# Expert blocks in a mixture-of-experts and attention kernel: requests placed ahead, one ranking pass for three batches, a new order of steps

**Profiler page.** How to read it: one execution, slowest core, us unless ns; L and a number is a source line. 1 busy time by engine, 2 the same in 40 slices (tenths; PEclk the granted TensorE clock), 3 DMA queues, 4 the chain that set the end, 5 groups by cost and what they waited for, 6 DMA issues and landing times.

```text
span 721.0 us, 8437 instructions
## 1 busy us (share of the span) xinstructions
PE 557.5 (77%) x2805; PEld 436.4 (61%) x2805; DVE 254.5 (35%) x726; ACT 211.4 (29%) x488; POOL 210.4 (29%) x318
## 2 busy tenths in 40 slices
PE   7988989966768765957689478958679756689993
PEld 6978978855656433424345344645369755579883
...
GB/s 284 416 185 30 45 49 54 143 91 65 91 95 55 44 22 9 0 29 1 0 1 8 22 1 1 8 22 26 25 23 92 150 95 96 92 58 45 59 41 19
DMA packets 54369, 46.74 MB, mean 65 GB/s; under 512 B 4739, under 2 KB 47796, under 8 KB 53686
## 3 DMA queue, kind: packets, MB, share of 16 engines
...
...
## 4 chain that ended last, share of the span: by engine, by line
PE 45%; POOL 17%; issue 12%; DVE 12%; DMA 7%; SPq 3%; ACT 2%; POOLq 0%; DVEq 0%; ACTq 0%
PE psA L685 13%; PE psB L701 12%; POOL got L1352 6%; DMA xsb<-sorted 6%; POOL sorted L1337 5%; PE psC L813 5%; PE psC L661 2%; PE psA L605 1%; PE psA L743 1%; DVE km L1215 1%; POOL kt L1414 1%; SPq L568 1%; PE psC L795 1%; DVE ysb L1133 1%; PE psC L774 1%
## 5 line engine op out<-in xcount | busy, mean ns | idle before, releaser
L1352 POOL DMA_INDIRECT got<-sorted,slots x48 | 47.2, 984 | 205.3 <-DMA sorted<-ysb 190.3
L882 ACT ACTIVATE R<-psA,cols 128x256 f32<-128x256 f32 x192 | 75.3, 475 | 102.8 <-PE psA L685 102.8
L701 PE MATMUL psB<-W,R 128*128 128x128 f32 x768 | 98.9, 284 | 2.5 <-DVE yd L1142 2.5
L701 PEld LDWEIGHTS psB<-W,R 128*128 128x128 f32 x768 | 96.5, 200 | 5.1 <-issue 3.2
L661 PE MATMUL psC<-ident,xsb 128*128 128x128 f32 x76 | 18.5, 335 | 63.3 <-DMA xsb<-sorted 62.4
L685 PE MATMUL psA<-xsT,wr 128*128 128x256 f32 x176 | 66.4, 545 | 0.0
L1133 DVE TENSOR_TENSOR ysb<-psB,b2r 128x256 f32<-128x256 f32 x22 | 9.3, 425 | 159.4 <-PE psB L701 159.4
L685 PE MATMUL psA<-xTd,W 128*128 128x256 f32 x256 | 64.5, 398 | 0.0
L701 PEld LDWEIGHTS psB<-wr,R 128*128 128x128 f32 x352 | 57.4, 247 | 3.1 <-issue 0.2
L1337 POOL DMA_INDIRECT sorted<-tokr,slots x48 | 47.9, 998 | 37.1 <-issue 13.0
L701 PE MATMUL psB<-wr,R 128*128 128x128 f32 x352 | 55.6, 325 | 0.0
...
## 6 DMA issues: line engine op xcount, KB each, us to landing
...
sorted<-tokr,slots POOLq DMA_INDIRECT x48, 2.2
```

Source lines behind the costliest of these rows:

```text
L701: last = nc.tensor.matmul(bank(g)[:, t * P:(t + 1) * P], hid[:, g % 2, c * ROWS + t * P:c * ROWS + (t + 1) * P], w[:, c, :], start=(c == 0 ...
L882: last = nc.scalar.activation(hid[:, g % 2, cs], ps(st)[:, cs], ACT.Gelu, bias=bias)
L1352: nc.gpsimd.indirect_dma_start(out=got[:, c % 2, k, t, :], out_offset=None, in_=xs[:, :], in_offset=bass.IndirectOffsetOnAxis(ap=slots[:, ...
```

**Old kernel.**

- median of three runs: 719.03 us
- profiled execution, its own time: 722.77 us
- its span: 721.0 us
- PE busy: 557.5 us (77%)
- VectorE, ScalarE, GpSimd busy: 254.5, 211.4, 210.4 us
- mean granted TensorE clock: 0.814
- DMA: 46.74 MB, mean 65 GB/s
- chain that ended last: PE 45%, POOL 17%, issue 12%, DVE 12%, DMA 7%, ACT 2%

**Task.**

```
x: 4 batches x 512 tokens x 128, float32; 8 experts, F = 512, top 2
def moe(x):                       # the same weights both times
    logits = (x @ gate_w + gate_b) / 0.9
    probs  = softmax over the two largest logits of a token
    h      = gelu(x @ w1[e] + b1[e]);  y = h @ w2[e] + b2[e]
    return layernorm(sum over e of probs[e] * y[e]) * ln_g + ln_b
def attention(x):                 # linear, 16 heads of 64
    qm, km = elu(q) + 1, elu(k) + 1
    kv = km^T v;  z = 1 / (qm . sum(km) + 1e-6)
    return (qm kv z) @ wo + bo
x = x + 0.5 * moe(layernorm(x))   # FFN1
x = x + attention(layernorm(x))
x = x + 0.5 * moe(layernorm(x))   # FFN2
```

**Patch.** The load step of a block is cut into `regs` (both registers, read once and kept for the store), `ldx` (rows), `ldw1` and `ldw2` (weights, the latter with the bias). Weights and bias have semaphores of their own, and rows wait no more for a weight slot. In FFN1 the three routed batches are ranked and placed in one pass (`GROUPS`), with sums over tiles on VectorE in place of chains of small matmuls. Normalised tokens of FFN1 lie in `xn`, so no two batches share a buffer; the transposed ones share one buffer `xTr` in place of two. A gather can be cut in parts. The list of steps, generated from loops before, is a literal string in another order.

```
+GROUPS = {(FFN1, 0): 1, (FFN1, 1): 3, **{(FFN2, n): 1 for n in range(NB)}}
-            if k + 2 in blocks:
-                t.append(("ld", r, k + 2 - first))
-            if k + 1 in blocks:
-                t.append(("tin", r, k + 1 - first, "C"))
-            t.append(("up", r, k))
-            t.extend(between.get(k, ()))
-            if k:
-                t.append(("down", r, k - 1))
-                if k - 1 in blocks:
-                    t.append(("st", r, k - 1 - first))
+ORDER = """
...
+down.0.6 up.0.8 ldx.0.1 down.0.7 up.0.9 down.0.8 up.0.10 down.0.9 gain up.0.11 down.0.10 up.0.12 plan.0.C down.0.11
+up.0.13 down.0.12 ldx.0.2 ldx.0.3 up.0.14 down.0.13 tin.0.0.C up.0.15 ldx.0.4 st.0.0 ldx.0.5 regs.0.8 st.0.1 ldx.0.6
+sc.0.1 down.0.14 regs.0.9 sc.0.2 sc.0.3 st.0.2 tin.0.1.C up.0.16 down.0.15 tin.0.2.C up.0.17 down.0.16 tin.0.3.C
...
+down.0.24 tin.0.11.C st.0.9 ldw2.0.12 ldx.0.14 stats.1.0.0.4 up.0.26 ldw1.0.13 down.0.25 tin.0.12.C regs.0.17 up.0.27
+down.0.26 st.0.10 wsplit.1 ldw2.0.13 ldx.0.15 tin.0.13.C up.0.28 ldw1.0.14 down.0.27 tin.0.14.C up.0.29 down.0.28
...
+K.3.3 denz.2 kv.3.0 kv.3.1 norm.2.1.0.4 tr.2.1.0.4.A Kf.3.2 Kf.3.3 lg.2.1.A glog.2.1 z.2.0 z.2.1
...
 @@ SyncE @@
+                elif kind == "regs":
+                    sp.wait_ge(plan_ready, half_of(r) + 1)
+                    first_of[r, i] = sp.value_load(plan[0:1, 0, i - FIXED:i - FIXED + 1], min_val=0, max_val=SORTED_ROWS - ROWS)
+                    expert_reg[r, i] = sp.value_load(plan[0:1, 1, i - FIXED:i - FIXED + 1], min_val=0, max_val=E - 1)
-                elif kind == "ld":
+                elif kind == "ldx":
                     wait_scatters(sp, 3 * (half_of(r) + 1))
                     if b >= XS_SLOTS:
                         sp.wait_ge(xsT_ready, b - XS_SLOTS + 1)
-                        if o >= WR_SLOTS:
-                            sp.wait_ge(b_free, before + 1)
-                        first = sp.value_load(plan[0:1, 0, i - FIXED:i - FIXED + 1], min_val=0, max_val=SORTED_ROWS - ROWS)
...
+                elif kind == "ldw1":
+                    if o >= WR_SLOTS:
+                        wait_full(sp, ("up", *over_unit(o - WR_SLOTS)))
+                    sp.dma_start(wr[:, o % WR_SLOTS, 0, :], ...).then_inc(w1_loaded[o % WR_SLOTS], 16)
+                elif kind == "ldw2":
+                    if o >= WR_SLOTS:
+                        sp.wait_ge(b_free, unit_no(*over_unit(o - WR_SLOTS)) + 1)
+                    sp.dma_start(wr[:, o % WR_SLOTS, 1, :]..., ...).then_inc(w2_loaded[o % WR_SLOTS], 16)
+                    sp.dma_start(b2r[:, o % WR_SLOTS, :], ...).then_inc(b2r_loaded[o % WR_SLOTS], 16)
 @@ TensorE, pos @@
-                    nc.tensor.matmul(o, below[:, :], M[:, :, :].rearrange("p t e -> p (t e)"), start=True, stop=False)
-                    for t in range(ST):
-                        nc.tensor.matmul(o[:, t * E:(t + 1) * E], ones[:, :], carry[:, :], start=False, stop=False)
-                    for t in range(1, ST):
-                        for u in range(t):
-                            last = nc.tensor.matmul(o[:, t * E:(t + 1) * E], ones[:, :], M[:, u, :], ...)
+                    nc.tensor.matmul(o, below[:, :], v["M"].rearrange("p t e -> p (t e)"), start=True, stop=False)
+                    nc.tensor.matmul(o, ones[:, :], v["sum"][:, 1, :, :].rearrange("p t e -> p (t e)"), start=False, stop=True)\
+                        .then_inc(full[ring], 1)
```

More of the change, by code:

```diff
@@ L53 @@
 YS_SLOTS = 3
[L55 to L90, removed]
@@ L93, in timeline @@
-def timeline():
[L95 to L116, removed]
-            if k + 2 in blocks:
-                t.append(("ld", r, k + 2 - first))
-            if k + 1 in blocks:
-                t.append(("tin", r, k + 1 - first, "C"))
-            t.append(("up", r, k))
-            t.extend(between.get(k, ()))
-            if k:
-                t.append(("down", r, k - 1))
-                if k - 1 in blocks:
-                    t.append(("st", r, k - 1 - first))
[L127 to L190, removed]
@@ new lines @@
+tin.0.15.C up.0.30 down.0.29 tin.0.16.C gat.0.1.0.2 wvT.A up.0.31 down.0.30 VW.0.A norm.1.0.0.4 tin.0.17.C up.0.32
+down.0.31 VW.1.A ldw1.0.17 st.0.14 tin.0.18.C up.0.33 down.0.32 up.0.34 ldw2.0.17 ldw1.0.18 xT.0.C down.0.33 down.0.34
+st.0.15 K.0.0 K.0.1 K.0.2 ldw2.0.18 Kf.0.0 Kf.0.1 K.0.3 gat.0.1.2.4 Kf.0.2 Kf.0.3 kv.0.0 kv.0.1 st.0.16 Q.0.0 Qf.0.0
+st.0.17 st.0.18 comb.0.1 ostats.0.1.0.4 kvout.0 fin.0.1.0.4 kv.0.2 kv.0.3 Q.0.1 Qf.0.1 ksum.0 stats.1.1.0.4 Q.0.2
+Qf.0.2 Q.0.3 Qf.0.3 G.0 norm.1.1.0.4 den.0 denz.0 xT.1.A z.0.0 z.0.1 z.0.2 out.0.0 z.0.3 gat.0.2.0.4 gat.0.3.0.4
@@ new lines @@
+comb.0.2 ostats.0.2.0.4 K.1.0 out.0.1 out.0.2 K.1.1 K.1.2 kv.1.0 Kf.1.0 xsh.0.2 fin.0.2.0.4 out.0.3 Kf.1.1 outc.0
+K.1.3 kv.1.1 stats.1.2.0.4 Kf.1.2 Q.1.0 Kf.1.3 Qf.1.0 Q.1.1 kv.1.2 Q.1.2 norm.1.2.0.4 Qf.1.1 oT.0 stats.2.0.0.4 kv.1.3
+Qf.1.2 xT.2.A Q.1.3 ksum.1 K.2.0 K.2.1 Qf.1.3 Kf.2.0 Kf.2.1 den.1 denz.1 kvout.1 K.2.2 Kf.2.2 norm.2.0.0.4 kv.2.0
+K.2.3 kv.2.1 Kf.2.3 G.1 comb.0.3 tr.2.0.0.4.A lg.2.0.A glog.2.0 z.1.0 z.1.1 Q.2.0 Q.2.1 rank.2.0 kv.2.2 out.1.0 z.1.2
+z.1.3 ostats.0.3.0.4 Qf.2.0 out.1.1 out.1.2 pos.2.0.A probs.2.0 xsh.0.3 Q.2.2 fin.0.3.0.4 Qf.2.1 stats.1.3.0.4 Qf.2.2
@@ new lines @@
+kv.2.3 ksum.2 out.1.3 oT.1 outc.1 sc.2.0 norm.1.3.0.4 kvout.2 Q.2.3 Qf.2.3 xT.3.A G.2 K.3.0 K.3.1 stats.2.1.0.4 Kf.3.0
+den.2 Kf.3.1 K.3.2 K.3.3 denz.2 kv.3.0 kv.3.1 norm.2.1.0.4 tr.2.1.0.4.A Kf.3.2 Kf.3.3 lg.2.1.A glog.2.1 z.2.0 z.2.1
+kv.3.2 z.2.2 Q.3.0 z.2.3 Qf.3.0 out.2.0 out.2.1 Q.3.1 Q.3.2 outc.2 rank.2.1 Qf.3.1 out.2.2 out.2.3 pos.2.1.A probs.2.1
+Q.3.3 oT.2 stats.2.2.0.4 sc.2.1 Qf.3.2 Qf.3.3 kv.3.3 norm.2.2.0.4 kvout.3 denz.3 ksum.3 den.3 tr.2.2.0.4.A lg.2.2.A
+glog.2.2 rank.2.2 pos.2.2.A sc.2.2 z.3.0 G.3 ldx.2.0 ldx.2.1 z.3.1 z.3.2 out.3.0 outc.3 z.3.3 ldx.2.2 probs.2.2
@@ new lines @@
+plan.2.A out.3.1 out.3.2 out.3.3 ldx.2.3 tin.2.0.C tin.2.1.C ldx.2.4 st.2.0 ldx.2.5 regs.2.8 oT.3 stats.2.3.0.4 up.2.0
+st.2.1 ldx.2.6 regs.2.9 tin.2.2.C st.2.2 ldx.2.7 norm.2.3.0.4 up.2.1 down.2.0 tin.2.3.C up.2.2 down.2.1 tin.2.4.C
+up.2.3 down.2.2 tr.2.3.0.4.C tin.2.5.C up.2.4 down.2.3 regs.2.10 st.2.3 xsh.2.0 xsh.2.1 lg.2.3.C glog.2.3 ldx.2.8
+rank.2.3 regs.2.11 tin.2.6.C st.2.4 up.2.5 down.2.4 ldx.2.9 ldw1.2.8 regs.2.12 tin.2.7.C st.2.5 ldw2.2.8 ldx.2.10
+up.2.6 down.2.5 tin.2.8.C ldw1.2.9 up.2.7 regs.2.13 st.2.6 down.2.6 tin.2.9.C up.2.8 ldw2.2.9 ldx.2.11 ldw1.2.10
@@ new lines @@
+down.2.16 up.2.18 down.2.17 up.2.19 down.2.18 up.2.20 down.2.19 st.2.14 up.2.21 down.2.20 up.2.22 down.2.21 ldw2.2.17
+up.2.23 ldw1.2.18 st.2.15 gat.2.0.0.4 gat.2.1.0.4 comb.2.0 ostats.2.0.0.4 down.2.22 up.2.24 gat.2.2.0.4 down.2.23
+ldw2.2.18 st.2.16 up.2.25 xsh.2.3 fin.2.0.0.4 st.2.17 st.2.18 store.0.0.4 down.2.24 store.1.0.4 comb.2.1 store.3.0.2
+up.2.26 down.2.25 up.2.27 down.2.26 ostats.2.1.0.4 ostats.2.3.0.2 up.2.28 down.2.27 store.2.0.4 fin.2.1.0.4
+fin.2.3.0.2 up.2.29 down.2.28 up.2.30 comb.2.2 store.3.2.4 down.2.29 up.2.31 down.2.30 ostats.2.2.0.4 fin.2.2.0.4
@@ L193, in bass_macaron_kernel @@
+up.2.32 down.2.31 up.2.33 down.2.32 up.2.34 down.2.33 down.2.34 ostats.2.3.2.4 fin.2.3.2.4
+"""
+def timeline():
+    steps = []
+    for word in ORDER.split():
+        kind, *a = word.split(".")
+        steps.append((kind, *(v if v in ("A", "C") else int(v) for v in a)))
+    return steps
 def bass_macaron_kernel(nc: bass.Bass, x_in, wq, bq, wk, bk, wv, bv, wo, bo, gate_w, gate_b,
@@ L210, in bass_macaron_kernel @@
             stats_no[st] = len(stats_no)
-        if k == "rank":
+        if k == "glog":
             job_no[st[1:3]] = len(job_no)
@@ L216, in bass_macaron_kernel @@
         if st[0] == "pos":
-            routed_no[st[1:3]] = len(routed_no)
+            for m in range(GROUPS[st[1:3]]):
+                routed_no[st[1], st[2] + m] = len(routed_no)
     used_by = {v: st for st, v in ring_use.items()}
@@ L230, in over_no, with over_unit @@
         return OVER * half_of(r) + i - FIXED
+    def over_unit(o):
+        h, i = divmod(o, OVER)
+        r = (FFN1, FFN2)[h]
+        return r, FIRST_BLOCK[r] + FIXED + i
     def expert_of(unit):
@@ L300, in bass_macaron_kernel, with route, part, group_of @@
         b1T = scratch(512, OVER, HC, E)
+        def route(group):
+            m = GROUPS[group]
+            n = m * ST * E
+            flat = spare[:, 1024:1024 + 10 * n] if m > 1 else small
+            def part(i, w):
+                v = flat[:, i * n:(i + w) * n]
+                return v.rearrange("p (t e) -> p t e", e=E) if w == 1 else v.rearrange("p (u t e) -> p u t e", u=w, e=E)
+            return {"L": part(0, 1), "A": part(1, 1), "X": part(2, 1), "M": part(3, 1), "sum": part(4, 2), "S": part(6, 2), "T": part(8, 2)}
+        def group_of(r, n):
+            return max(g for g in GROUPS if g[0] == r and g[1] <= n)
         bk2 = km[0:2, 0, :]
@@ L322, in bass_macaron_kernel @@
         half = sb("half", [P, ST])
-        two = sb("two", [P, ST])
```

(139 more changed lines are left out.)

134 lines of the change are left out of this document (65 added, 69 removed).

**Estimate beforehand.** TensorE was taken to be bound by transfers requested too late. Savings of 45, 36, 8, 4 and 12 us summed to 105 of 719; with 5 kept back, the forecast was 618 us, 8 times in 10 between 590 and 648.

**Effect.** Faster: a run takes 28.6% less time than it did.

The changed kernel takes 514.9 us (four runs, 512.23 to 515.62), where the kernel before takes 720.47 us beside it. The ratio is 0.714, with a 95% interval of 0.710 to 0.718: 205.6 us saved, against 101 us forecast (719 to 618). The profiled execution has a span of 513.5 us, with TensorE busy 457.1 us (89%) and a mean granted clock of 0.939, where it was 0.814.

What follows compares the result with a forecast made beforehand.

Steps and rivals of the forecast that it cites:

- Late requests bound the blocks: In FFN blocks, rows are requested too late; requests ahead make a unit 4.6 us, saving 45, 36 and 8 us.
- the front: At the kernel's front, fewer position matmuls and one ranking pass instead of three save about 4 us.
- No new limit from transfers: In the blocks, DMA engines go from 0.29 to about 0.7 busy, so bandwidth sets no new limit.
- The 5 us that the forecast kept back for gathers: Gathers that now meet a tighter TensorE were allowed 5 us, taken off the 105 us saved.
- The clock as a second cost of a wait: In two block stretches, idling holds the granted clock at 0.68 and 0.77; without these waits it is 1.00.
- Attention: In attention, the new order takes part of 23.6 us of key waits and of scatters ahead of FFN2: 12 us.
- The other side: Across blocks and front, SyncE's single order and scatters after three ranked batches lose gains: 731 us; slower by over 1% 0.025.

**Why the forecast had the direction but half the size.**

**The main cause has two parts of nearly equal weight, and the forecast priced one.** The parts are the place of the requests for rows and weights, and the order of all other steps. The new code with both of them old takes 722.6 us, as the kernel before. With the order of SyncE's requests alone changed, it fell to 612.3 us. With the list of the other engines alone changed (and one ranking pass), the requests still late, it fell to 616.3 us. Both together give 514.9 us. The list's gain lies in attention: with attention alone put back into the old order, the changed kernel takes 599.2 us, 84 us more. The forecast was 101 us saved, and 206 were.

**Late requests bound the blocks: right, and sized a little short.** The forecast said that a block's rows are requested only after an eviction three units earlier, and that requests made ahead would leave TensorE's own work. It priced the two FFN stages at 45, 36 and 8 us saved, 89 in all, from 4.6 us for a unit (an up and a down product of one block); the unit takes 3.74 us where it took 9.97. Of the 110 us that requests ahead saved when they alone were changed, 109 lie in the two FFN stages. Some 13 of them only make good what the new code had lost at first: TensorE waited 75.4 us for rows there and 62.4 us in the kernel before. In the change as a whole FFN1 went from 232 to 171 us, near the 57 us forecast for it with the front, and FFN2 from 195 to 145, 50 us where 36 were forecast.

**No new limit from transfers: right.** The forecast put the DMA engines at 0.7 busy; the trace of the changed kernel shows 0.57 in FFN1's blocks and 0.67 in FFN2's, and TensorE waits 1.5 us in all for weights. The 5 us that the forecast kept back for gathers against a tighter TensorE weren't needed: from the last block's transposes to the end it is 78 us, and it was 83.

**The clock as a second cost of a wait: right.** The forecast counted on the granted clock, 0.68 and 0.77 in the block stages before, rising to 1.00 with the waits gone. It did. That the clock is a cost of its own was shown apart: with requests left late and 12 products of the identity put into each of 16 waits, the kernel before took 682.9 us instead of 719.8: a unit went from 9.97 to 7.34 us. So of the 6.2 us that a unit loses in the change, 2.6 are clock (1.2 GHz, the lower of two levels, in part of each unit) and 3.6 are wait. The Trainium skill, in "TensorE: Matmul & The Clock Gate", section "HAM oscillation — how this bites in real kernels", describes a kernel in which each wait for a transfer lowers the clock, so that every piece of work behind it starts at the lower level. The trace agrees in this: behind a wait of 3.41 us the eight matrix instructions of `up` take 3.62 us, where they take 1.89 with the wait filled. It differs in one thing: the work between two waits is longer than the wait here, 6.6 us (201.91 to 208.50), and in that kernel it is shorter.

**The front: about right.** Fewer position matmuls and one ranking pass were to give 4 us. The first block's transposes start at 84.6 us instead of 89.8, and at 88.6 with the new code under the old list and three passes. So most of it came with the new list and the one pass together; the pass was not tried by itself.

**Attention: the step that failed.** The forecast allowed 12 us, taking "part of the 23.6 us" of waits for key features and of the scatters ahead of FFN2. Attention went from 294 to 198 us, 96 us, and 85 of them are the order: with the old order of attention put back it takes 283 us. Two things were wrong in that term. It looked at one row of waits, where TensorE's idle time in the stretch was 74.6 us by its busy time alone, and it had no term for the clock of 0.77 there, while it had counted the clock as recoverable in the blocks. After the change the idle time is 26.0 us, and the busy time is 172.0 us at a clock of 0.92. With the old order put back they are 84 and 198 us at 0.81, so the order is worth some 58 us of idle time and 26 of busy time; the other 21 us of busy time came with the rest of the change. Unused products of the identity in the eight longest waits of the old order gave only 9 us back, so the clock alone was not the greater part.

**What held attention.** Every engine walks one list in order. Eight gathers, 9.9 us of GpSimd, stood ahead of the sum of key features. VectorE waited 12.9 us for that sum, and TensorE 9.7 us for VectorE. The new list puts such work elsewhere: VectorE's wait for the sum falls from 21.2 to 1.4 us, and is 17.4 us with the old order of attention put back, while the work of VectorE, ScalarE and GpSimd is the same within 4 us each. The forecast read "TensorE waits for VectorE" and didn't follow the wait one engine further. This is one chain, read from the trace. How the 85 us divide among the moved steps is not settled; no single step was moved by itself.

**The other side: present, but small.** The forecast's way to a slower kernel was that SyncE's single queue would hold all requests behind one, and that scatters which start after three batches are ranked would delay the first block, 731 us in all. The scatters do run from 50.5 to 81.0 us and the first block waits 6.0 us for its rows, but it still starts 5 us earlier than before; and nowhere in the blocks does a held request show as a long wait.
